# Graph attention over 200,000 edges on one core: bias written into the banks by ScalarE, queries multiplied from the banks, indices and harmonics fetched another way

## The diff under test

- Bias: ScalarE writes the bias, broadcast, into banks 4 and 5 for each chunk (lay_bias), after VectorE has read the chunk before out of them. The four products of ones and bias are gone; the other twelve accumulate onto what the banks hold. Two products before the loop open the banks.
- Queries: VectorE multiplies the key half by gq straight from the banks into wkq; ScalarE copies only the value half, into wv.
- Indices: the list of all indices (12.5 KB a partition) is no longer kept in SBUF and copied by GpSimd for each four chunks; SyncE fetches the indices of four chunks from DRAM.
- Harmonics: for each eight chunks SyncE copies the harmonics in DRAM into a layout in which the even and the odd ones of a chunk each lie in one run (10 KB and 8 KB); the broadcast reads take those runs instead of rows of 2 KB. The broadcast goes from the same number of bytes to the same tile.
- ScalarE's loop is aligned to an address that is a multiple of 128.

```diff
@@ -82,10 +82,13 @@
         turn(i)
 
 
-def steps(engine, step):
+def steps(engine, step, block=None):
+
 
     for n in range(-1, R0):
         step(Chunk(0, n), None, None, None)
+    if block:
+        engine.addr_align(block)
     with engine.Fori(0, TURNS) as i:
         for k in range(UN):
             m = i * FINDS + k // GC
@@ -106,6 +109,7 @@
     chaind = dram("chaind", (EC,), fp32)
     rankd = dram("rankd", (EP,), bf16)
     rows = dram("rows", (EP, RW), fp32)
+    shc = dram("shc", (NC, S * CH), fp32)
 
     ctx = ExitStack()
     with ctx:
@@ -165,7 +167,15 @@
 
 
 
-        load = sem("load")
+        load, sh_laid = sem("load"), sem("sh_laid")
+
+        def lay_harmonics(sp, at):
+
+            of = shc[bass.ds(at, UN), :].rearrange("c (s n) -> c s n", s=S)
+            rows_of = shT[:, bass.ds(at * CH, UN * CH)].rearrange("s (c n) -> c s n", c=UN)
+            sp.dma_start(of[:, 0:ST, :], rows_of[:, 0:S:2, :]).then_inc(sh_laid, 16)
+            sp.dma_start(of[:, ST:S, :], rows_of[:, 1:S:2, :]).then_inc(sh_laid, 16)
+
         pool_passed, sp_passed, act_passed = sem("pool_passed"), sem("sp_passed"), sem("act_passed")
 
 
@@ -213,23 +220,22 @@
                 @block.sync
                 def _(sp):
                     sp.dma_start(wq[:, :], Wq).then_inc(wq_in, 16)
+                    lay_harmonics(sp, 0)
...
-                    sp.wait_ge(w2_zero, 3)
+                    sp.wait_ge(w2_zero, 2)
-                    b2_row = b2.rearrange("(a o) k -> a (o k)", a=1)
-                    sp.dma_start(b2t[0:1, :], b2_row).then_inc(weights_in, 16)
-                    sp.dma_start(b2t[32:33, :], b2_row).then_inc(weights_in, 16)
+                    sp.dma_start(b2t[:, :], b2.rearrange("o k -> (o k)").partition_broadcast(P)).then_inc(weights_in, 16)
-                              (idn[:, :], ident), (mn[:, :], mean64), (fold[:, :], halves), (idx_all[:, :], idx))
+                              (idn[:, :], ident), (mn[:, :], mean64), (fold[:, :], halves))
...
@@ -392,7 +387,8 @@
...
             hidlo = ms("hidlo", [P, CH], f32r)
-            ww = ms("ww", [P, 2, TC, KV])
+            wkq = ms("wkq", [P, 2, TC, O])
+            wv = ms("wv", [P, 2, TC, O])
             z = ms("z", [P, ST, CH])
...
@@ -451,10 +448,16 @@
...
                             sp.sem_inc(sp_passed, 1)
-                        at = bass.ds(c.value() * CH, CH)
-                        by_d = lambda a: a.unsqueeze(0).broadcast_to([D, a.shape[0], CH])
-                        sp.dma_start(shb[0:D, s, :, :], by_d(shT[0:S:2, at])).then_inc(sh_in[s], 16)
-                        sp.dma_start(shb[D:P, s, 0:ST - 1, :], by_d(shT[1:S:2, at])).then_inc(sh_in[s], 16)
+                        if c.r % UN == 0:
+                            sp.wait_ge(sh_laid, 32 * c.turn(UN) + 32)
+                            sp.sem_inc(sp_passed, 1)
+                        if (c.r + 3) % UN == 0 and (c + 3).there():
+                            lay_harmonics(sp, (c + 3).value())
+                        row = bass.ds(c.value(), 1)
+                        line = lambda a: a.rearrange("p j n -> p (j n)").unsqueeze(1)
+                        sp.dma_start(line(shb[0:D, s, :, :]), shc[row, 0:ST * CH].partition_broadcast(D)).then_inc(sh_in[s], 16)
+                        sp.dma_start(line(shb[D:P, s, 0:ST - 1, :]),
+                                     shc[row, ST * CH:S * CH].partition_broadcast(D)).then_inc(sh_in[s], 16)
 
...
@@ -480,6 +483,16 @@
...
                         sp.dma_start(nmf[:, s, 0:P], src.unsqueeze(1).broadcast_to([GT, H, P])).then_inc(nm_in[s], 16)
+
+                    def indices(g):
+
+                        s, b = g.r // GC % 2, g + (-GC - 1)
+                        if g.old(2 * GC):
+                            sp.wait_ge(x_in[GC - 1], 16 * TC * (b.turn(GC) + 1))
+                            sp.sem_inc(sp_passed, 1)
+                            sp.wait_ge(q_in[GC - 1], 16 * TC * (b.turn(GC) + 1))
+                            sp.sem_inc(sp_passed, 1)
+                        sp.dma_start(idxs[:, s, :], idx[:, bass.ds(g.value() * 2 * TC, GC * 2 * TC)]).then_inc(idx_in[s], 16)
 
...
@@ -508,7 +522,9 @@
...
                             masks(g)
-
+                        g = t + (GC + 1)
+                        if g.r % GC == 0 and g.there():
+                            indices(g)
 
...
@@ -528,11 +539,8 @@
...
                             pool.sem_inc(pool_passed, 1)
-                        if c.r % GC == GC - 1 and (c + 1).there():
-
-                            indices(c + 1)
                         if c.r % GC == 0:
-                            pool.wait_ge(idx_made, c.turn(GC) + 1)
+                            pool.wait_ge(idx_in[c.r // GC % 2], 16 * (c.turn(2 * GC) + 1))
                             pool.sem_inc(pool_passed, 1)
...
@@ -574,12 +581,16 @@
...
 
+                    def lay_bias():
+
+                        f(wb, b2w[:, :].unsqueeze(1).broadcast_to([P, TC, KV]), ACT.Copy).then_inc(bias_laid, 1)
+
                     def edge_weights(t):
...
                             act.wait_ge(vv_done, t.value() - 1)
-                        f(ww[:, s, :, :], wb, ACT.Copy).then_inc(ww_done, 1)
+                        f(wv[:, s, :, :], wb[:, :, O:KV], ACT.Copy).then_inc(ww_done, 1)
 
...
@@ -656,6 +667,9 @@
...
                             z_first_part(c, 1)
+                        if t.there() and c.there():
+                            act.wait_ge(wkq_done, t.value() + 1)
+                            lay_bias()
                         if b.there():
...
@@ -676,7 +690,9 @@
...
                     act.wait_ge(lastd_in, 16)
-                    steps(act, step)
+                    act.wait_ge(w_opened, 1)
+                    lay_bias()
+                    steps(act, step, block=P)
 
...
@@ -708,7 +724,9 @@
...
                         dve.wait_ge(q_in[t.slot(4)], 16 * TC * (t.turn(4) + 1))
-                        v.tensor_tensor(ww[:, s, :, 0:O], ww[:, s, :, 0:O], gq[:, t.slot(4), :, :], ALU.mult).then_inc(wkq_done, 1)
+                        if t.old(2):
+                            dve.wait_ge(kq_done, n - 2)
+                        v.tensor_tensor(wkq[:, s, :, :], wb[:, :, 0:O], gq[:, t.slot(4), :, :], ALU.mult).then_inc(wkq_done, 1)
 
...
@@ -736,10 +754,10 @@
...
                             dve.wait_ge(attn_done, n - 1)
-                        v.tensor_tensor(kq[:, :, :], tpb[:, :, 0:O], ww[:, s, :, 0:O], ALU.mult).then_inc(kq_done, 1)
+                        v.tensor_tensor(kq[:, :, :], tpb[:, :, 0:O], wkq[:, s, :, :], ALU.mult).then_inc(kq_done, 1)
                         if t.old(UN):
                             dve.wait_ge(sum_full, 2 * (n - UN))
-                        v.tensor_tensor(rv[:, t.slot(UN), :, 0:O], tpb[:, :, O:KV], ww[:, s, :, O:KV], ALU.mult).then_inc(vv_done, 1)
+                        v.tensor_tensor(rv[:, t.slot(UN), :, 0:O], tpb[:, :, O:KV], wv[:, s, :, :], ALU.mult).then_inc(vv_done, 1)
 
...
@@ -843,14 +861,13 @@
...
                         pe.wait_ge(hidlo_done, c.value() + 1)
-                        if c.old(1):
-                            pe.wait_ge(ww_done, c.value())
+                        pe.wait_ge(bias_laid, c.value() + 1)
+                        onto = dict(start=False, skip_group_check=True)
                         for k in range(TC):
                             e = slice(k * P, (k + 1) * P)
-                            mm(wb[:, k, :], ones[:, :], b2hl[:, :], start=True, stop=False)
-                            mm(wb[:, k, :], hidhi[:, e], w2hi[:, :], start=False, stop=False)
-                            mm(wb[:, k, :], hidlo[:, e], w2hi[:, :], start=False, stop=False)
-                            last = mm(wb[:, k, :], hidhi[:, e], w2lo[:, :], start=False, stop=True)
+                            mm(wb[:, k, :], hidhi[:, e], w2hi[:, :], stop=False, **onto)
+                            mm(wb[:, k, :], hidlo[:, e], w2hi[:, :], stop=False, **onto)
+                            last = mm(wb[:, k, :], hidhi[:, e], w2lo[:, :], stop=True, **onto)
                         last.then_inc(w_full, 1)
...
@@ -895,6 +912,9 @@
...
 
+                    for b in (4, 5):
+                        last = mm(banks[b], w2hi[:, 0:P], chi[:, 0:2, :], start=True, stop=True)
+                    last.then_inc(w_opened, 1)
                     steps(pe, step)
...
         edges.close()

```

More of the change, by code:

```diff
@@ L154, in gnn_kernel @@
         w2lo = eb("w2lo", [P, KV], f32r)
-        b2hl = eb("b2hl", [P, KV], f32r)
-        ones = eb("ones", [P, P], f32r)
-        idx_all = eb("idx_all", [P, 2 * EC], i32)
+        b2w = eb("b2w", [P, KV])
         ndcol = eb("ndcol", [P, EC])
@@ L178, in gnn_kernel @@
             b2t = ps("b2t", [P, KV])
-            b2p = ps("b2p", [P, KV])
-            b2h = ps("b2h", [P, KV], f32r)
-            onesf = ps("onesf", [P, P])
             xq = ps("xq", [D, G, CH])
@@ L204, in gnn_kernel @@
```

(22 more changed lines are left out.)

## The computation

```python
# N = 12500 nodes, E = 200000 edges sorted by dst, D = 64, S = 9, H = 8 heads of 16, O = 128
def tensor_product(x_e, sh, w, C):                 # C: [D, S, O]
    acc = sh[:, 0:1] * (x_e @ C[:, 0, :])
    for s in range(1, S):
        acc = acc + sh[:, s:s + 1] * (x_e @ C[:, s, :])
    return acc * w
def mlp2(x, w1, b1, w2, b2):
    return relu(x @ w1 + b1) @ w2 + b2
q = (x @ Wq).reshape(n, H, DQK)
x_dst = x[src]
wk = mlp2(edge_features, k_w1, k_b1, k_w2, k_b2)    # [E, 128]
wv = mlp2(edge_features, v_w1, v_b1, v_w2, v_b2)
k = tensor_product(x_dst, edge_sh, wk, Cqk).reshape(-1, H, DQK)
v = tensor_product(x_dst, edge_sh, wv, Cv).reshape(-1, H, DV)
attn = einsum('ehd,ehd->eh', q[dst], k)
# softmax of attn over the edges of one dst; weighted sum of v per dst; W_out, W_self,
# normalisation over the nodes, residual and layer norm;
# then mean of the edge features per dst, a three-product MLP, residual and layer norm
```

## Where the time went without the edit

| | before |
|---|---|
| median of 3 runs | 4930.99 us (4928.78 to 4931.81) |
| span of the profiled execution | 4933.6 us |
| TensorE (PE) busy | 4682.7 us, 95% |
| weight loads (PEld) busy | 4427.9 us, 90% |
| VectorE (DVE) busy | 4055.8 us, 82% |
| ScalarE (ACT) busy | 3264.3 us, 66% |
| GpSimd (POOL) busy | 3620.1 us, 73% |
| DMA | 679344 packets, 1003.24 MB, mean 203 GB/s |

### Profiler output for the unedited kernel

One profiled execution on the slowest core, in us unless ns is written; L12 is line 12 of the kernel. 1 busy time (PEld: TensorE's weight loads), 2 busy tenths in 40 slices (PEclk: granted clock), 3 DMA queues, 4 the chain that ended last, 5 costly groups with the idle time before them and its releaser, 6 DMA issues. The chain is left out here.

```text
span 4933.6 us, 115249 instructions
## 1 busy us (share of the span) xinstructions
PE 4682.7 (95%) x35555; PEld 4427.9 (90%) x35555; DVE 4055.8 (82%) x5047; ACT 3264.3 (66%) x6486; POOL 3620.1 (73%) x3494
## 2 busy tenths in 40 slices
PE   7999999999999999999999999999999999998256
PEld 6999999999999999999999999999999999998144
DVE  5888888888888888888888888888888888886335
ACT  2576666677666667776666677666667766666136
POOL 3777777777777777777777777777777777775370
PEclk9999999999999999999999999999999999999578
DMA  8899999999999999999999999999999999997230
GB/s 218 195 217 218 215 215 219 216 216 216 218 216 216 217 217 216 216 218 216 215 218 216 217 215 219 215 216 217 216 217 217 218 215 214 219 217 158 93 79 27
DMA packets 679344, 1003.24 MB, mean 203 GB/s; under 512 B 105939, under 2 KB 364053, under 8 KB 679045
## 3 DMA queue, kind: packets, MB, share of 16 engines
q1 hardware_dynamic: 560740, 750.71, 68.3%
q0 software_dynamic: 112960, 242.16, 21.2%
q10 hardware_dynamic: 5600, 9.83, 0.7%
HBM read 823.43 MB, written 178.93 MB: 203 GB/s over the span
## 5 line engine op out<-in xcount | busy, mean ns | idle before, releaser
L838 PE MATMUL psum<-chi,zhi 128*128 128x256 f32 x7840 | 2190.7, 286 | 0.0
L545 POOL DMA_INDIRECT gq<-qtab,idxs x1568 | 1836.5, 1171 | 477.8 <-issue 477.5
L841 PE MATMUL psum<-clo,zhi 128*128 128x256 f32 x7840 | 2114.7, 279 | 0.0
L540 POOL DMA_INDIRECT gx<-in_xg,idxs x1568 | 1490.9, 951 | 464.7 <-issue 448.0
L840 PE MATMUL psum<-chi,zlo 128*128 128x256 f32 x6272 | 1747.6, 279 | 0.0
L696 DVE TENSOR_TENSOR z<-psum,shb 128x1536 f32<-128x1536 f32 (+1 forms) x784 | 1132.7, 1486 | 424.9 <-PE psum L810 424.9
L838 PEld LDWEIGHTS psum<-chi,zhi 128*128 128x128 f32 x7840 | 1472.7, 188 | 1.9 <-issue 1.9
L841 PEld LDWEIGHTS psum<-clo,zhi 128*128 128x128 f32 x7840 | 1471.8, 188 | 0.0
L840 PEld LDWEIGHTS psum<-chi,zlo 128*128 128x128 f32 x6272 | 1178.3, 188 | 2.0 <-issue 2.0
L619 ACT ACTIVATE ot<-psum 128x400 f32<-128x400 f32 x784 | 400.1, 510 | 940.5 <-PE psum L868 939.2
L590 ACT ACTIVATE zhi<-z 128x1536 fp32r<-128x1536 f32 (+1 forms) x784 | 1008.2, 1286 | 1.9 <-DVE z L696 1.9
(11 more groups left out here) (220 smaller groups left out, 6051.4 us busy)
## 6 DMA issues: line engine op xcount, KB each, us to landing
shb<-in_shT SPq DMA_DIRECT2D x392, 640.0 KB
shb<-in_shT SPq DMA_DIRECT2D x392, 512.0 KB
rows<-ot SPq DMA_DIRECT2D x392, 416.0 KB
e<-in_eT SPq DMA_DIRECT2D x392, 128.0 KB
drow<-rankd SPq DMA_DIRECT2D x392, 128.0 KB
gx<-in_xg,idxs POOLq DMA_INDIRECT x1568
gq<-qtab,idxs POOLq DMA_INDIRECT x1568
qtab<-qs ACTq DMA_DIRECT2D x25, 256.0 KB, 5.4
```

The lines of the kernel that those rows point to most:

```text
L540: nc.gpsimd.indirect_dma_start(out=gx[:, s, k, :], out_offset=None, in_=xg[:, :], in_offset=bass.IndirectOffsetOnAxis(ap=ids[:, k:k + 1], ...
L545: nc.gpsimd.indirect_dma_start(out=gq[:, s, k, :], out_offset=None, in_=qtab[:, :], in_offset=bass.IndirectOffsetOnAxis(ap=ids[:, TC + k:T ...
L838: mm(tpb[:, k, :], zhi[:, s, j, e], chi[:, j, :], start=(j == 0), stop=False)
L841: last = mm(tpb[:, k, :], zhi[:, s, j, e], clo[:, j, :], start=False, stop=(j == ST - 1))
```

## On the chip

The edit hardly moved the run time (-0.19%).

The changed kernel took 4921.43 us (median of 20 runs), the kernel before 4933.06 us (median of 20 runs on the same chip): a ratio of 0.9981, 95% interval 0.9974 to 0.9987. That is about 12 us by the medians and 9 us by the ratio: a gain that is clear of the noise, but far inside the 2% up to which two kernels count as the same. The forecast was a gain of about 158 us.

The account below looks back on a forecast made before the run. TensorE was taken as the bound, GpSimd as the risk: 4931 - 184 - 5 = 4742 us if TensorE stays the bound; the likeliest chunk, 10.96 us, gains 153 us instead. Predicted 4773 us, range 4730 to 4860.

Parts of the forecast that it names:

- TensorE is the bound before: In the loop: TensorE sets the pace, busy for all 1,000.00 of 1,000 us, at 11.35 us a chunk.
- four products at 0.117 us: TensorE's stream: four bias products per chunk go, 0.47 us per chunk, times 392 chunks 184 us.
- the 4742 us that TensorE alone was to allow: Whole kernel, if TensorE stays the bound: 4931 - 184 - 5 = 4742 us.
- The start of the kernel would lose 5 us: Lead-in: the 1.6 MB load of all indices and some small vector work go, about 5 us less time.
- ScalarE's extra pass and the transfers cost nothing: Loop: ScalarE takes about 0.5 us more per chunk and has room; transfer engines, 0.97 busy, should lose load.
- GpSimd would need about 10.8 us a chunk: GpSimd's loop: eight gathers, a quarter row fetch and the loss make about 10.8 us, against TensorE's 10.88.
- the likeliest chunk would take 10.96: Loop: likeliest chunk 10.96 us, a gain of 0.39 x 392 = 153 us.
- the loss was taken as 0.4 to 0.5 us a chunk: GpSimd: a gather starting inside VectorE's zlo subtraction takes 1.36 us instead of 0.94; loss 0.4 to 0.5 us a chunk.
- The index copy, 0.56 us per four chunks, would go: GpSimd's loop: the copy of indices, 0.56 us per four chunks, leaves its stream.
- The query product, no longer with two operands in SBUF, would help: VectorE beside GpSimd's gathers: the query product no longer has two SBUF operands, which helps; no size given.
- The rival: GpSimd's loop: gathers meeting the subtraction's start lose 1.3 us each chunk; 11.6 us a chunk, about 5020 us; slower 0.05.

## Review

### Why the prediction was wrong: the gathers lose twice what was assumed

**The main cause.** The loop had two streams of the same length: TensorE's and GpSimd's, about 11.35 and 11.34 us a chunk of 512 edges. The change shortened TensorE's by 0.40 us a chunk; GpSimd's stayed, at 11.31, and TensorE waits for the gathered rows instead (53.9 us of waits before the transposes of gx in 2,500 us, none before). Three runs show it. With the four bias products simply left out of the kernel before and nothing else changed, the kernel took 4921.8 us, the time of the whole change. With the change and one gather in eight left out it took 4764.1 us. With the change and the gathers freed of what lengthened them, next, it took 4763.3 us.

**What makes GpSimd so long.** An indirect gather takes 0.94 us and the next starts 1.25 us after its start, when nothing is in its way: 8 x 1.25 = 10.0 us a chunk, and a quarter of a row fetch 0.37. The rest, 0.95 us a chunk in the changed kernel ((1,140 - 944) x 4 + (985 - 944) x 4 ns), comes mostly from gathers that start while VectorE subtracts two operands in SBUF (zlo = z - zhi, 2.35 us): 189 of the 223 us that gathers and row fetches lost in 2,500. Such a gather lasts until 0.2 us after the subtraction's end, unless it starts within about 0.02 us of its start; then it takes 0.94 us. When the changed kernel's subtraction read one of its two operands from a PSUM bank (its result is then not the low part, but its length of 2.35 us is the same), those gathers took 0.94 us, and the kernel 4763.3 us. The Trainium skill, "SBUF — State Buffer", section "Who interferes with whom", states that a VectorE instruction with two SBUF inputs contends with a GpSimd instruction that reads SBUF, through a read interface the two share. The trace agrees for gathers, which read their indices there: 1.53 us against 0.94. The same section infers, for a probe in which tensor_tensor did not stall DMAs, that it takes only the read interface while the generation of descriptors needs the write interface; the indirect DMAs of this kernel are lengthened all the same, by 0.42 us when one started 1.26 us into the subtraction and by 1.16 us when one started 0.46 us in. Whether the reading of the indices or the descriptors are held up, no run here separates.

**Why the two came out so nearly even.** The index copy that left GpSimd had cost 0.10 us a chunk (0.57 us and a gap of 0.16 us in place of one of 0.30, per four chunks). Of this the gathers and row fetches took back 0.06 us: they lost 208 us in 2,500 before, 0.95 us a chunk, and 223 us after, 1.01. Inside zlo the loss rose from 125 to 189 us; elsewhere it fell from 84 to 34, of which 20 us are those that had started inside the query product while that read two operands from SBUF. The 0.04 us left, times 392 chunks, are 16 us; 12 were gained.

**The steps of the prediction.**

- TensorE is the bound before, and four products at 0.117 us are worth 0.47 us a chunk, 184 us: right in kind and nearly in size. With the gathers relieved in both kernels, the change was worth 4914.5 - 4763.3 = 151 us. The products of the edge weights took 1.88 us before and 1.43 after in one chunk of each timeline, but averaged over 224 chunks 0.40 came out (11.35 to 10.95), 157 us in all. In the main for this reason the 4742 us that TensorE alone was to allow were 21 us too few against the 4763.3 measured.
- The start of the kernel would lose 5 us: it did not. The first transposes of the loop begin 80.8 us after the start, 79.2 us before.
- ScalarE's extra pass and the transfers cost nothing: right. ScalarE went from 699 to 768 us in 1,000, 0.7 us a chunk where 0.5 was put, and had room for it. The transfer engines were not relieved in share (0.97 to 0.96), though packets fell by 23%. They are no bound either: with half of the harmonics not fetched, 20% fewer bytes, they fell to 0.72 and the kernel did not gain.
- GpSimd would need about 10.8 us a chunk, less than TensorE, and the likeliest chunk would take 10.96: this step failed. The mechanism was named, the size was not: the loss was taken as 0.4 to 0.5 us a chunk, the loss of the one gather shown, which started 1.22 us into a subtraction of 2.37. It measured 0.95, and GpSimd 11.31. The kernel before had the warning: the gathers' means of 1,170 and 950 ns already hold a loss of 0.93 us a chunk, and GpSimd was full at 11.34 us a chunk, without one wait for a slot. A stream that is never kept waiting has no proven room; behind the 0.5 us of loss that were to vanish stood only the query product, which was worth 0.09 us a chunk.
- The index copy, 0.56 us per four chunks, would go, which by its length is 55 us: right in kind, too large. With the copy put back the kernel took 4934.9 us, 13 us more; there it took 0.34 us and replaced part of a gap.
- The query product, no longer with two operands in SBUF, would help: it did, by 20 us in 2,500, and the loss inside zlo grew by more.
- The rival, that gathers would go on meeting the subtraction and make GpSimd the bound, had the right mechanism and the wrong sign; at its loss of 1.3 us each chunk the kernel would have been slower (5020 us), at the measured 0.95 it came out just even.

**What stays open.** Why the loss inside the subtraction grew after the change by about as much as the rest of the stream shrank, and why the whole loss grew further when half of the harmonics were not fetched (4969.4 us). The moment at which a gather starts beside the subtraction depends on when rows land and on everything before it on VectorE, and no run varied that alone. Nor do these runs say whether GpSimd's loss in the kernel before was a fixed length or had stretched to fill TensorE's turn: GpSimd never waited there and yet kept TensorE's pace.

### What to carry to other kernels

Before you price work taken from the busiest engine, add up busy and "issue" time of every other engine per turn of the loop: one that has no wait for another engine anywhere is a second bound, however its busy share looks (here 78%). Average the loss over the whole stage rather than reading it off one instance. Take the long instances of an instruction as part of its price until a run shows them gone, and look at what runs beside them. Here, where GpSimd's gathers were that bound, an operand of VectorE's long subtraction in PSUM instead of SBUF, or one gather fewer, each opened the way for the gain on TensorE (4763 and 4764 us).

### What the runs showed of the hardware

- An indirect gather of 128 rows that starts inside a VectorE subtraction of two SBUF operands ends 0.2 us after it: 1.36 to 2.1 us in the rows shown, against 0.94. One that starts within about 0.02 us of the subtraction's start takes 0.94 (about 40 of 131 in 1,000 us). With one operand in PSUM it is 0.94 throughout (181 gathers).
- The transfer engines' share of 0.96 to 0.97 was no sign that they held the loop up: they went on to 226 GB/s at 0.99, and a cut of 20% of the bytes brought no time. Runs of 8 to 10 KB instead of 2 KB made 23% fewer packets at practically the same share.
- A copy of 128x32 integers on GpSimd took 0.22 us while the loop was filling and 0.56 us in the middle of the loop of the kernel before, 0.34 on average when it was put back into the changed kernel.
- Behind a wait of 2.8 us TensorE's granted clock was 0.50, the lower of its two levels, for 3.4 us.
